# Dynamic convolution with the mixed kernels as stationary operand, 512 pixels streamed, and images pipelined

## The chip, the cores and the metric

The kernel runs on one NeuronCore of a Trainium2 chip. The metric is device time of the whole program, in microseconds (us); a profile is one execution taken by the hardware profiler. TensorE (PE) multiplies matrices into PSUM, PEld is its loading of the stationary operand, VectorE (DVE) and ScalarE (ACT) work element by element, GpSimd (POOL) moves and gathers, SyncE (SP) issues transfers.

## The reference

A vision network of four layers, each a token mixer and a mixture of experts, on 16 images of 64 channels and 32 x 32 pixels, in fp32. The mixer of the last layer is a dynamic convolution: four 3 x 3 kernels are mixed, for each image, by gates that come from the image's mean.

```python
def _L3_conv_ref(x, att_w, weight, bias, gamma, beta, run_mean, run_var):
    pooled = x.mean(axis=(2, 3))
    att = jax.nn.sigmoid(pooled @ att_w.T)
    agg_w = jnp.einsum('bk,koipq->boipq', att, weight)
    agg_b = att @ bias
    out = jax.vmap(conv_one)(x, agg_w) + agg_b[:, :, None, None]      # 3 x 3, padding 1
    inv = gamma / jnp.sqrt(run_var + 1e-05)
    out = (out - run_mean[None, :, None, None]) * inv[None, :, None, None] + beta[None, :, None, None]
    return jax.nn.relu(out)
...
x = x + _L3_conv_ref(_ln_c(x), ...)      # _ln_c: norm over the 64 channels of each pixel
t = _to_tokens(x)
t = t + _L3_ffn_ref(_ln_t(t), ...)       # _ln_t: the same norm, with another eps
```

## The kernel before

The program is a chain of stages, and each stage is a block: every engine has its own list of instructions, engines wait for each other by semaphores, and a barrier ends the block. First come the attention and the deformable layer with the first experts, in one long block; then, in the order of the list `STAGES`, the experts of layer 1, linear attention, the experts of layer 2, the dynamic convolution (`dynamic_conv`, from L1784), and the experts of layer 3. No planner is at work; the order of each engine is the order of the code. Two tensors stay in SBUF throughout: `state`, the residual stream, and `normed`, its normed copy, both 128 pixels on partitions by 128 tiles by 64 channels; an image is 8 tiles.

`layer_norm` (L136) is a block of its own over all 128 tiles: VectorE takes mean, difference and variance in four chunks, ScalarE squares and takes the root, and VectorE scales three chunks and GpSimd one (L160). `dynamic_conv` begins with such a norm, and `image_experts` (L549) begins with the next one.

Inside `dynamic_conv`, a loop over 16 images runs on four engines with single buffers. GpSimd copies the image's 8 tiles twice side by side into `stage` (L1855). TensorE sums the pixels by 8 products with a column of ones (L1866), and transposes the 8 tiles (L1872), so that `image_ps` holds 64 channels twice, on partitions 0 to 63 and 64 to 127. ScalarE copies `image_ps` into the padded `image` three times, shifted by -1, 0 and +1 pixels (L1904); two of the shifts lie on top of each other in the partitions, so that one product covers two horizontal taps. VectorE copies the sums (L1920), TensorE multiplies them by the gate weights (L1877), ScalarE takes the sigmoid (L1909), and VectorE mixes the four kernels into `mix_w` by one scale and three multiply-adds (L1926, L1928), and the biases into `shift` (L1934 to L1939). TensorE then convolves (L1886): for each of the 8 pixel tiles, 6 products with 128 pixels as the stationary operand and 64 columns of `mix_w` streamed; the result has pixels on partitions. VectorE scales it, adds the shift and adds it, cut off at zero, to `state` (L1942, L1945, L1946). The waits named `before(b)` let no engine overwrite what the previous image still needs: the next image is placed only when the convolution of this one is done.

Of the kernel before, what the change touches and what calls it, by code (L numbers as in the profile page):

```python
# [20 lines left out]
N = H * W  # L21
P = 128
# [41 lines left out]
class Chain:  # L64
# [10 lines left out]
    def end(self):  # L75
        assert self.n == self.counted.per, (self.counted.sem, self.n)

# [1705 lines left out]

def dynamic_conv(k, c, w):  # L1784

    nc = k.nc
    name, kernels, side = "dyn", 4, 3
    pairs = 2 * side
    padded = H + side - 1
    layer_norm(k, f"{name}_norm", k.state, k.normed, CHANNEL_LN_EPS)  # L1790
    staged = k.counter("image_staged")
    pooled = k.counter(f"{name}_pooled")
    pool_copied = k.counter(f"{name}_pool_copied")
    gate_ready = k.counter(f"{name}_gate_ready")
    gate_done = k.counter(f"{name}_gate_done")
    transposed = k.counter("image_transposed")
    image_ready = k.counter(f"{name}_image_ready", side)
    weights_ready = k.counter(f"{name}_weights_ready")
    conv_done = k.counter(f"{name}_conv_done")
    conv_taken = k.counter(f"{name}_conv_taken")  # L1800
    shift_ready = k.counter(f"{name}_shift_ready")
    steps = k.counter(f"{name}_steps", 2 * kernels + 2)
    prepared = k.counter(f"{name}_prepared", 0)
    deviation = k.counter(f"{name}_deviation")
    with ExitStack() as ctx:
        kernel_w = k.sbuf(ctx, f"{name}_kernel_w", [P, kernels, pairs, C])
        att_w = k.sbuf(ctx, f"{name}_att_w", [C, kernels])
        biases = k.sbuf(ctx, f"{name}_biases", [P, kernels, C])
        gamma, beta, run_mean, run_var, inv, offset, shift = (
            k.sbuf(ctx, f"{name}_{n}", [P, 1, C])  # L1810
            for n in ("gamma", "beta", "run_mean", "run_var", "inv", "offset", "shift"))
        stage = k.sbuf(ctx, f"{name}_stage", [P, TILES, 2, C])
        image = k.sbuf(ctx, f"{name}_image", [P, 2, padded, W])
        pool = k.sbuf(ctx, f"{name}_pool", [C, P])
        gate = k.sbuf(ctx, f"{name}_gate", [P, kernels])
        mix_w = k.sbuf(ctx, f"{name}_mix_w", [P, pairs, C])
# [629 lines left out]
```

## Time and profile before

| what | value |
|---|---|
| median of 3 runs | 19752.91 us (19737.28 to 19768.85) |
| profiled execution | 19785.53 us, span 19783.7 us |
| PE busy | 14346.3 us (73%), 61092 matmul records |
| DVE busy | 12216.5 us (62%) |
| POOL busy | 10266.8 us (52%) |
| ACT busy | 4817.0 us (24%) |
| TensorE's mean granted clock | 0.741 of 2.4 GHz |

Shares of the span are averages over stages of quite different nature, so a stage is read by a window of its own. The busy digits of the 40 slices (495 us each) show how the span ends:

```profile
PE   5777767777776777777676777767775588987585
DVE  2235775675577467557746755774675488886313
PEclk9867767776776677677767767776776698997555
```

The slices with VectorE at 8 are linear attention, the third last and second last digits are the experts of layer 2 with the norm behind them and the dynamic convolution, and the last one holds the experts of layer 3. An fp32 product appears as two records of PE, an fp32 transpose as one.

### The profile page before, as it was taken

The page shows a single profiled execution, that of the slowest core. Times are in us where ns is not written, and L with a number is a line of the kernel's source. Part 1 is how long each engine was busy: PE and PEld are TensorE (multiplying, and loading weights), DVE is VectorE, ACT ScalarE, POOL GpSimd, SP SyncE. Part 2 cuts the span into 40 slices and gives each one's busy share as a digit, 9 for nine tenths or more (in the row PEclk, how much of TensorE's full clock was granted, in tenths as well). Part 3 has the DMA queues.
Part 4 walks back from the last instruction along what each step waited for, and adds up shares of the span by engine and source line. Part 5 has one row for each costly group of instructions (what it writes and reads, how often), then busy time and mean ns, then how long its engine had stood idle before and what let it go on. Part 6 is the DMA issues. An engine that isn't in the chain of part 4 may idle for free. (4 is left out here: it accounts for less than half of the span.)

```text
span 19783.7 us, 192622 instructions
## 1 busy us (share of the span) xinstructions
PE 14346.3 (73%) x61092; PEld 8864.5 (45%) x61092; DVE 12216.5 (62%) x14402; ACT 4817.0 (24%) x7430; POOL 10266.8 (52%) x10757
## 2 busy tenths in 40 slices
PE   5777767777776777777676777767775588987585
PEld 3455435444543544454354545445442244443362
DVE  2235775675577467557746755774675488886313
ACT  2422222222222222222222222222222222122212
POOL 0047776776777677677767767776774000000000
PEclk9867767776776677677767767776776698997555
DMA  1012332232233223223322322332332000000000
GB/s 37 18 34 70 91 84 55 76 97 60 69 90 87 54 75 96 61 68 86 89 56 76 96 61 68 86 90 55 78 90 58 6 0 0 0 0 2 5 0 13
DMA packets 784006, 1106.72 MB, mean 56 GB/s; under 512 B 472064, under 2 KB 579809, under 8 KB 782253
## 3 DMA queue, kind: packets, MB, share of 16 engines
q0 software_dynamic: 440320, 864.71, 16.8%
q1 hardware_dynamic: 342792, 231.16, 5.0%
q8 instruction: 431, 7.06, 0.2%
q14 instruction: 463, 3.79, 0.1%
HBM read 1048.14 MB, written 49.00 MB: 55 GB/s over the span
## 5 line engine op out<-in xcount | busy, mean ns | idle before, releaser
L1052 POOL DMA_INDIRECT def_patches<-def2a_table,def_index x3136 | 2990.5, 954 | 1112.4 <-issue 922.4
L1052 POOL DMA_INDIRECT def_patches<-def2b_table,def_index x3136 | 2973.8, 948 | 1004.1 <-issue 938.7
L1698 DVE TENSOR_TENSOR def_patches<-def_patches,def_sums_ps 128x1344 f32<-128x1344 f32 (+3 forms) x1408 | 1974.6, 1402 | 2365.0 <-DMA def_patches<-def1b_table,def_index 756.0
L1194 PE MATMUL pre_ps<-pre_work,attn_value 128*32 128x128 f32 x18432 | 3250.6, 335 | 0.0
L1700 DVE TENSOR_REDUCE def_sums_ps<-def_patches 128x336 f32<-128x1344 f32 (+3 forms) x1408 | 3094.7, 2198 | 48.6
L1194 PEld LDWEIGHTS pre_ps<-pre_work,attn_value 128*32 128x32 f32 x18432 | 2265.2, 134 | 775.1 <-issue 560.8
L1184 PE MATMUL pre_ps<-ident,pre_work 128*128 128x128 f32 x9216 | 2028.1, 359 | 557.0 <-ACT pre_work L1432 528.7
L1439 ACT ACTIVATE pre_work<-pre_ps 128x512 f32<-128x512 f32 x2304 | 1375.5, 597 | 4296.7 <-PE pre_ps L1184 4272.8
L1358 PE MATMUL def_wide_ps<-def_off_w,def_image 128*128 128x98 f32 (+4 forms) x12640 | 2275.5, 316 | 3.6 <-ACT def_image L1492 3.6
L1171 PE MATMUL pre_ps<-attn_turned 64*128 64x512 bf16 x2304 | 869.5, 465 | 1861.7 <-DVE attn_low L1605 1626.1
L1605 DVE CUSTOM_DVE_ANT_0 pre_logits<-pre_ps,attn_bias 128x1024 f32<-128x1024 f32 x1152 | 1410.1, 1224 | 1194.3 <-PE pre_ps L1171 759.3
L1358 PEld LDWEIGHTS def_wide_ps<-def_off_w,def_image 128*128 128x128 f32 (+1 forms) x12640 | 1948.6, 214 | 420.3 <-issue 166.7
L1432 ACT ACTIVATE pre_work<-pre_logits,attn_low 128x1024 f32<-128x1024 f32 x1152 | 1319.8, 1146 | 3014.5 <-DVE attn_low L1605 3013.8
L1184 PEld LDWEIGHTS pre_ps<-ident,pre_work 128*128 128x128 f32 x9216 | 1306.4, 179 | 1612.9 <-issue 1456.0
L1052 POOL DMA_INDIRECT def_patches<-def1a_table,def_index x1600 | 1515.4, 947 | 632.4 <-issue 480.6
L1052 POOL DMA_INDIRECT def_patches<-def1b_table,def_index x1600 | 1526.5, 954 | 487.6 <-issue 487.0
L2312 DVE SCALAR_TENSOR_TENSOR lin_depthwise<-lin_wide,lin_depth,lin_depthwise 128x1024 f32<-128x1024 f32 x1152 | 1480.2, 1285 | 41.3
L1052 POOL DMA_INDIRECT def_patches<-def0a_table,def_index x576 | 546.7, 949 | 1517.3 <-DVE def_index L1669 1194.5
L2168 PE MATMUL lin_work<-lin_merged,lin_image 128*128 128x384 f32 (+1 forms) x3328 | 1164.3, 505 | 0.0
L2120 POOL COPY lin_stage<-normed 128x512 f32 x32 | 18.7, 613 | 2136.5 <-PE lin_image_ps L2132 2056.5
L1171 PEld LDWEIGHTS pre_ps<-attn_turned 64*128 64x128 bf16 x2304 | 134.2, 98 | 2130.5 <-DVE attn_low L1605 1825.9
L2168 PEld LDWEIGHTS lin_work<-lin_merged,lin_image 128*128 128x128 f32 (+1 forms) x3328 | 626.9, 194 | 567.7 <-issue 98.4
(327 smaller groups left out, 15323.0 us busy)
## 6 DMA issues: line engine op xcount, KB each, us to landing
attn_bias<-bias_windows SPq DMA_DIRECT2D x576, 240.0 KB
def_patches<-def2a_table,def_index POOLq DMA_INDIRECT x3136
def_patches<-def2b_table,def_index POOLq DMA_INDIRECT x3136
def_patches<-def1a_table,def_index POOLq DMA_INDIRECT x1600
def_patches<-def1b_table,def_index POOLq DMA_INDIRECT x1600
def_patches<-def0a_table,def_index POOLq DMA_INDIRECT x576
def_patches<-def0b_table,def_index POOLq DMA_INDIRECT x576
def_stage<-mid_normed SPq DMA_DIRECT2D x34, 256.0 KB
```

What stands on the lines that cost most here:

```text
L1052: nc.gpsimd.indirect_dma_start(patches[:, n % BUFFERS, (t - first) * s.patch:(t - first + 1) * s.patch], None, v.table[:], bass.IndirectOf ...
L1171: last = nc.tensor.matmul(front[:, halves[half]], turned[rows, 0, h // 2, t * P:t * P + P], turned[rows, 1, h // 2, halves[half]], start=T ...
L1184: last = nc.tensor.transpose(middle[:, j * P:j * P + P], probs[:, i % 2, at * P:at * P + P], c["ident"][:])
L1194: last = nc.tensor.matmul(back[lane:lane + LANE, t * P:t * P + P], value[:, at, h, :], probs_t[:, i % 2, at * P:at * P + P], start=(at == ...
L1358: nc.tensor.matmul(to, image[rows, x, first:first + ROWS, :].rearrange("c h w -> c (h w)"), s.off_w[rows, n, :], start=(n == 0), stop=False)
L1432: nc.scalar.activation(probs[:, unit % 2, :], logits[:, unit % 2, :], ACT.Exp, scale=-1.0, bias=low[:, unit:unit + 1], accum_out=row_sum[: ...
L1439: nc.scalar.activation(probs_t[:, unit % 2, halves[half]], middle, ACT.Copy).then_inc(taken.sem, 1)
L1605: v_.tensor_tensor_reduce(logits[:, unit % 2, :], front, window, -1.0, HUGE, ALU.add, ALU.min, low[:, unit:unit + 1]).then_inc(biased.sem, 1)
L1698: step.then(v_.tensor_tensor(corners, corners, over(shares, one), ALU.mult))
L1700: step.then(v_.tensor_reduce(by_tap, flat.rearrange("p (k f c) -> p k c f", f=4, c=one), AX, ALU.add))
L2168: last = nc.tensor.matmul(to[:, 0:dense], pixels, merged[rows, n, :], start=(n == 0), stop=(n == LIN_PAIRS - 1))
L2312: total = v.scalar_tensor_tensor(to, pixels, weight, to, ALU.mult, ALU.add)
```

## The change

Only `dynamic_conv`, the layout of its weights, and the first line of `image_experts` change.

The operands of the convolution change places. `mix_w` becomes the stationary operand (64 columns), and 512 pixels, half an image, are streamed; the result has channels on partitions, the first half image on partitions 0 to 63 of `conv_ps` and the second on 64 to 127. ScalarE places a fourth copy, shifted by one row, so that 5 products instead of 6 cover the nine taps: three pairs of the left and middle column, one pair out of the right column, and a last one by itself. The first copy also sums its pixels by ScalarE's accumulator, which replaces the pooling products.

With channels on partitions the batch norm and the Relu become one activation with a scale and a bias per partition (`activate`). TensorE transposes the result back, four tiles of 128 (`give_back`), and VectorE adds it to `state`. The norm that opened the experts of layer 3 is now taken image by image behind that addition: mean and difference on VectorE, square on ScalarE, variance on VectorE, root on ScalarE, reciprocal and scaling on VectorE, an image later.

The loop is written out for 16 images, most tiles have two buffers, and each engine's order interleaves neighbouring images: in turn b TensorE transposes image b+1, convolves image b, computes the gate of b+1 and gives back b-1.

```diff
+class Steps:
+    def __init__(self, counter, engine):
+        self.counter, self.engine, self.n = counter, engine, 0
+    def then(self, instruction):
+        self.n += 1
+        instruction.then_inc(self.counter.sem, 1)
+        self.engine.wait_ge(*self.counter.at(self.n))
...
-    layer_norm(k, f"{name}_norm", k.state, k.normed, LN_EPS)
+    if layer < 3:
+        layer_norm(k, f"{name}_norm", k.state, k.normed, LN_EPS)
...
-        kernel_w = k.sbuf(ctx, f"{name}_kernel_w", [P, kernels, pairs, C])
...
+        kernel_w = k.sbuf(ctx, f"{name}_kernel_w", [P, kernels, DYN_PRODUCTS, C])
...
+        stage = k.sbuf(ctx, f"{name}_stage", [P, 2, TILES, 2, C])
+        image = k.sbuf(ctx, f"{name}_image", [P, 2, 2, padded, W])
...
+        mix_w = k.sbuf(ctx, f"{name}_mix_w", [P, 2, DYN_PRODUCTS, C])
+        activations = k.sbuf(ctx, f"{name}_activations", [P, 2, HALF])
...
+        conv_ps = k.psum(ctx, f"{name}_conv_ps", [P, 2, HALF])
+        back_ps = k.psum(ctx, f"{name}_back_ps", [P, HALF])
...
-            staged.open_with(gp)
-            with gp.Fori(0, B) as b:
-                gp.wait_ge(*transposed.before(b))
+            for b in range(B):
+                if b >= 2:
+                    gp.wait_ge(*transposed.at(b - 1))
                 for copy in range(2):
-                    last = nc.gpsimd.tensor_copy(stage[:, :, copy, :], k.normed[:, batch(b), :])
+                    last = nc.gpsimd.tensor_copy(stage[:, b % 2, :, copy, :], k.normed[:, tiles(b), :])
                 last.then_inc(staged.sem, 1)
...
+            def turn(b):
+                pe.wait_ge(*staged.at(b + 1))
+                if b >= 1:
+                    pe.wait_ge(*image_ready.at(4 * b))
                 for j in range(TILES):
                     last = nc.tensor.transpose(image_ps[:, j * P:j * P + P],
...
+                                               stage[:, b % 2, j].rearrange("p a c -> p (a c)"), c["ident"][:])
                 last.then_inc(transposed.sem, 1)
...
+            def attend(b):
+                pe.wait_ge(*pooled.at(b + 1))
+                if b >= 1:
+                    pe.wait_ge(*gate_done.at(b))
+                nc.tensor.matmul(gate_ps[:, 0:kernels], pool[C:P, b % 2:b % 2 + 1].to_broadcast([C, P]), att_w[C:P, :],
+                                 start=True, stop=True).then_inc(gate_ready.sem, 1)
+            def convolve(b, half):
+                if half == 0:
+                    pe.wait_ge(*image_ready.at(4 * (b + 1)))
+                    pe.wait_ge(*weights_ready.at(b + 1))
+                    if b >= 2:
+                        pe.wait_ge(*activated.at(b - 1))
+                for n in range(DYN_PRODUCTS):
+                    rows = slice(0, C if n == DYN_PRODUCTS - 1 else P)
+                    of, first = (0, n) if n < side else (1, 2 * (n - side))
+                    first += half * H // 2
+                    last = nc.tensor.matmul(conv_ps[half * C:half * C + C, b % 2, :], mix_w[rows, b % 2, n, :],
+                                            image[rows, b % 2, of, first:first + H // 2, :].rearrange("c h w -> c (h w)"),
+                                            start=(n == 0), stop=(n == DYN_PRODUCTS - 1))
+                if half == 1:
+                    last.then_inc(conv_done.sem, 1)
+            def give_back(b):
+                pe.wait_ge(*activated.at(b + 1))
+                if b >= 1:
+                    pe.wait_ge(*added.at(b))
+                for j in range(TILES // 2):
+                    last = nc.tensor.transpose(back_ps[:, j * P:j * P + P], activations[:, b % 2, j * P:j * P + P],
+                                               c["ident"][:])
+                last.then_inc(returned.sem, 1)
+            turn(0)
+            attend(0)
+            for b in range(B):
+                if b + 1 < B:
+                    turn(b + 1)
+                convolve(b, 0)
+                if b + 1 < B:
+                    attend(b + 1)
+                if b >= 1:
+                    give_back(b - 1)
+                convolve(b, 1)
+            give_back(B - 1)
...
+            def place(b):
+                act.wait_ge(*transposed.at(b + 1))
+                if b >= 2:
+                    act.wait_ge(*conv_done.at(b - 1))
+                for copy, (x, higher) in enumerate(((1, 0), (0, 0), (2, 0), (2, 1))):
+                    rows = slice(C, P) if copy in (0, 3) else slice(0, C)
                     to, source = shifted(x - side // 2)
...
+                    first = side // 2 - higher
+                    placed = image[rows, b % 2, x // 2, first:first + H, to]
+                    pixels = image_ps[rows].rearrange("c (h w) -> c h w", w=W)[:, :, source]
+                    if copy == 0:
+                        nc.scalar.activation(placed, pixels, ACT.Copy,
+                                             accum_out=pool[rows, b % 2:b % 2 + 1]).then_inc(pooled.sem, 1)
+                        act.sem_inc(image_ready.sem, 1)
+                    else:
+                        nc.scalar.activation(placed, pixels, ACT.Copy).then_inc(image_ready.sem, 1)
+            def open_gate(b):
+                act.wait_ge(*gate_ready.at(b + 1))
+                if b >= 2:
+                    act.wait_ge(*shift_ready.at(b - 1))
+                nc.scalar.activation(gate[:, b % 2, :], gate_ps[:, 0:kernels], ACT.Sigmoid,
+                                     scale=1.0 / N).then_inc(gate_done.sem, 1)
+            def activate(b):
+                act.wait_ge(*conv_done.at(b + 1))
+                act.wait_ge(*shift_ready.at(b + 1))
+                if b >= 2:
+                    act.wait_ge(*returned.at(b - 1))
+                nc.scalar.activation(activations[:, b % 2, :], conv_ps[:, b % 2, :], ACT.Relu,
+                                     bias=shift[:, b % 2:b % 2 + 1], scale=inv[:, 0:1]).then_inc(activated.sem, 1)
+            place(0)
+            open_gate(0)
+            for b in range(B + 2):
+                if 1 <= b <= B:
+                    activate(b - 1)
+                if b + 1 < B:
+                    place(b + 1)
+                    open_gate(b + 1)
+                if b >= 2:
+                    act.wait_ge(*variance.at(b - 1))
+                    nc.scalar.activation(dev[:], var[:], ACT.Sqrt).then_inc(deviation.sem, 1)
+                if 1 <= b <= B:
+                    act.wait_ge(*centred.at(b))
+                    nc.scalar.activation(squares[:], k.normed[:, tiles(b - 1), :], ACT.Square).then_inc(squared.sem, 1)
...
+            def mix(b):
+                dve.wait_ge(*gate_done.at(b + 1))
+                at = b % 2
+                if b >= 2:
+                    dve.wait_ge(*conv_done.at(b - 1))
+                    dve.wait_ge(*activated.at(b - 1))
                 for n in range(kernels):
+                    share = gate[:, at, n:n + 1]
                     if n == 0:
...
+                        mixed = v.tensor_scalar(mix_w[:, at], kernel_w[:, 0], share, None, ALU.mult)
                     else:
...
+                        mixed = v.scalar_tensor_tensor(mix_w[:, at], kernel_w[:, n], share, mix_w[:, at],
                                                        ALU.mult, ALU.add)
                     if n < kernels - 1:
                         step.then(mixed)
                 mixed.then_inc(weights_ready.sem, 1)
...
+                step.then(v.tensor_tensor(by_kernel[:], biases[:], gate[:, at, :], ALU.mult))
+                step.then(v.tensor_reduce(shift[:, at:at + 1], by_kernel[:], AX, ALU.add))
+                v.tensor_tensor(shift[:, at:at + 1], shift[:, at:at + 1], offset[:], ALU.add).then_inc(shift_ready.sem, 1)
+            mix(0)
+            for b in range(B + 2):
+                if b >= 2:
+                    dve.wait_ge(*squared.at(b - 1))
+                    step.then(v.tensor_reduce(var[:], squares[:], AX, ALU.add))
+                    v.tensor_scalar(var[:], var[:], 1.0 / C, LN_EPS, ALU.mult, ALU.add).then_inc(variance.sem, 1)
+                if b + 1 < B:
+                    mix(b + 1)
+                if 1 <= b <= B:
+                    one, of_state = k.normed[:, tiles(b - 1), :], k.state[:, tiles(b - 1), :]
+                    dve.wait_ge(*returned.at(b))
+                    v.tensor_tensor(by_half(of_state), back_ps[:].rearrange("p (t h c) -> p h t c", t=TILES // 2, c=C),
+                                    by_half(of_state), ALU.add).then_inc(added.sem, 1)
+                    dve.wait_ge(*added.at(b))
+                    step.then(v.tensor_reduce(mean[:], of_state, AX, ALU.add))
+                    step.then(v.tensor_scalar(mean[:], mean[:], 1.0 / C, None, ALU.mult))
+                    v.tensor_tensor(one, of_state, over(mean[:], C), ALU.subtract).then_inc(centred.sem, 1)
+                if b >= 2:
+                    one = k.normed[:, tiles(b - 2), :]
+                    dve.wait_ge(*deviation.at(b - 1))
+                    step.then(v.reciprocal(inverse[:], dev[:]))
+                    v.tensor_tensor(one, one, over(inverse[:], C), ALU.mult).then_inc(scaled.sem, 1)
+            dve.wait_ge(*scaled.at(B))
+            step.end()
...
+    taps = [((n, 0), (n, 1)) for n in range(3)] + [((0, 2), (1, 2)), ((2, 2), None)]
+    rows = np.zeros((2, C, DYN_KERNELS, DYN_PRODUCTS, C), np.float32)
+    for n, pair in enumerate(taps):
+        for half, tap in enumerate(pair):
+            if tap:
+                rows[half, :, :, n, :] = weight[:, :, :, tap[0], tap[1]].transpose(2, 0, 1)
```

What stands on TensorE for one image before (`dyn_stage` is the staged image, `dyn_image` the padded one, `dyn_conv_ps` the convolution's result):

```order
L1866 MATMUL dyn_pool_ps<-ones,dyn_stage 64x1 x8
L1870 ISA
L1872 MATMUL dyn_image_ps<-ident,dyn_stage 128x128 x8
L1875 REGISTER_ALU
L1877 MATMUL dyn_gate_ps<-dyn_att_w,dyn_pool 128x4
L1878 ISA
L1886 MATMUL dyn_conv_ps<-dyn_mix_w,dyn_image 128x64 x48
```

And for one image in the middle of the stage now, where a row of `dyn_conv_ps` is half an image and `dyn_back_ps` receives the transposes back:

```order
L1885 MATMUL dyn_image_ps<-ident,dyn_stage 128x128 x8
L1906 MATMUL dyn_conv_ps<-dyn_image,dyn_mix_w 64x512 x5
L1893 MATMUL dyn_gate_ps<-dyn_att_w,dyn_pool 128x4
L1917 MATMUL dyn_back_ps<-ident,dyn_activations 128x128 x4
L1906 MATMUL dyn_conv_ps<-dyn_image,dyn_mix_w 64x512 x5
```

The pooling products are gone, 48 products became 10, and transposes of the next image and of the previous result stand between the convolution's halves.

What stands on ScalarE for one image before, with its two table loads:

```order
L1904 ACT_TABLE_LOAD
L1904 ACTIVATE dyn_image<-dyn_image_ps 64x32x31
L1904 ACTIVATE dyn_image<-dyn_image_ps 64x1024
L1904 ACTIVATE dyn_image<-dyn_image_ps 64x32x31
L1907 REGISTER_ALU
L1909 ACT_TABLE_LOAD
L1909 ACTIVATE dyn_gate<-dyn_gate_ps 128x4
```

And now, from one Relu to the square that ends the turn (`dyn_pool` is the accumulated sum, `dyn_dev` the root of the variance):

```order
L1965 ACTIVATE dyn_activations<-dyn_conv_ps,dyn_shift,dyn_inv 128x512
L1947 ACTIVATE dyn_image,dyn_pool<-dyn_image_ps 64x1024
L1951 ACTIVATE dyn_image<-dyn_image_ps 64x32x31 x3
L1957 ACT_TABLE_LOAD
L1957 ACTIVATE dyn_gate<-dyn_gate_ps 128x4
L1978 ACT_TABLE_LOAD
L1978 ACTIVATE dyn_dev<-dyn_var 128x8
L1981 ACTIVATE dyn_squares<-normed 128x512
```

The copies of image b+1 and its gate now stand between the Relu of image b-1 and its square; the square root brings a table load of its own, and the sigmoid's load stands behind the copies.

## Rows read from the trace of the kernel before

**Rows 1.** one window, the stage: busy us (instructions) by engine, then PEclk, DMA, GB/s

```profile
18630.00:19302.00 672.00, 541.66 (x1952) 444.70 (x1952) 97.35 (x224) 91.80 (x96) 18.71 (x32) 0.50 0.00 0
```

**Rows 2.** timeline of one image: start us, us, engine, line, operation, [idle before]

```profile
18925.61 1.97 PE L1872 MATMUL dyn_image_ps<-ident,dyn_stage 128*128 128x128 f32 x8
...
18927.51 0.59 PE L1877 MATMUL dyn_gate_ps<-dyn_att_w,dyn_pool 64*128 64x4 f32 x2
...
18927.68 1.28 ACT L1904 ACT_TABLE_LOAD   x1 [35.95 <-PE dyn_image_ps L1872]
...
18928.97 3.05 ACT L1904 ACTIVATE dyn_image<-dyn_image_ps 64x992 f32<-64x992 f32 x3
...
18933.33 0.17 ACT L1909 ACTIVATE dyn_gate<-dyn_gate_ps 128x4 f32<-128x4 f32 x1
...
18933.54 0.42 DVE L1926 TENSOR_SCALAR dyn_mix_w<-dyn_kernel_w,dyn_gate 128x384 f32<-128x384 f32 x1 [6.51 <-ACT dyn_gate L1909]
...
18933.99 1.93 DVE L1928 SCALAR_TENSOR_TENSOR dyn_mix_w<-dyn_kernel_w,dyn_gate,dyn_mix_w 128x384 f32<-128x384 f32 x3
```

**Rows 3.** timeline at the stage's two ends, and the norm behind it

```profile
18625.34 1.87 DVE L1832 MEMSET dyn_image<- 128x2176 f32 x1 [9.26 <-PEq L223]
...
18630.09 1.16 POOL L1855 COPY dyn_stage<-normed 128x512 f32 x2 [18.36 <-PEq L39]
...
19331.19 10.12 DVE L160 TENSOR_TENSOR normed<-normed,moe_norm_inv 128x2048 f32<-128x2048 f32 x3
...
19331.24 5.72 POOL L160 TENSOR_TENSOR normed<-normed,moe_norm_inv 128x2048 f32<-128x2048 f32 x1 [109.89 <-DVE moe_norm_inv L194]
```

**Rows 4.** groups by line, VectorE, early stages: busy us, mean ns, idle before

```profile
L1616 DVE TENSOR_TENSOR pre_state<-pre_ps,pre_state 128x512 f32<-128x512 f32 x33 | 22.8, 691 | 192.2 <-PE pre_ps L1281 152.0 <-PE pre_ps L1278 40.3
...
L1538 DVE TENSOR_REDUCE pre_mean<-pre_state 128x8 f32<-128x512 f32 x48 | 32.9, 686 | 67.4 <-DMA pre_state<-in_x 64.5 <-DVE def_share L1674 0.4
...
L1539 DVE TENSOR_SCALAR pre_mean<-pre_mean 128x8 f32<-128x8 f32 x64 | 12.0, 188 | 2.2
```

**Rows 5.** groups by line, all engines, from 18000 us to the end

```profile
L1886 PE MATMUL dyn_conv_ps<-dyn_mix_w,dyn_image 128*128 128x64 f32 (+1 forms) x1536 | 474.3, 446 | 126.8 <-issue 126.8
...
L2312 DVE SCALAR_TENSOR_TENSOR lin_depthwise<-lin_wide,lin_depth,lin_depthwise 128x1024 f32<-128x1024 f32 x48 | 61.7, 1285 | 1.7
...
L186 DVE TENSOR_TENSOR normed<-state,moe_norm_mean 128x2048 f32<-128x2048 f32 x8 | 17.8, 2286 | 0.1
...
L1939 DVE TENSOR_TENSOR dyn_shift<-dyn_shift,dyn_offset 128x64 f32<-128x64 f32 x16 | 3.6, 224 | 0.6
...
L2288 ACT ACTIVATE lin_divisor<-lin_work,lin_eps 128x512 f32<-128x512 f32 x8 | 5.5, 687 | 25.0 <-PE lin_work L2209 25.0
...
L2281 ACT ACTIVATE lin_queries<-lin_work 128x512 f32<-128x512 f32 x4 | 2.4, 597 | 9.1 <-PE lin_work L2193 9.1
```

**Rows 6.** groups by line, ScalarE, early stages

```profile
L1432 ACT ACTIVATION_READ_ACCUMULATOR pre_work<-pre_logits,attn_low 128x1 f32 x1010 | 189.2, 187 | 0.0
...
L1407 ACT ACTIVATE pre_logits<-pre_stage 128x512 f32<-128x512 f32 x45 | 28.3, 629 | 451.1 <-DVE pre_stage L1540 451.1
```

**Rows 7.** timeline, TensorE: four 512-column products at either clock

```profile
17327.90 3.69 PE L2209 MATMUL lin_work<-lin_queries,lin_heads 128*128 128x512 f32 x8 [0.76 <-ACT lin_queries L2281]
...
19458.04 7.19 PE L481 MATMUL moe_hid<-moe_tokens,moe_w_now 65*128 65x512 f32 x8 [2.60 <-ACT moe_tokens L508]
```

**Rows 8.** windows of 3 us in two other stages, columns as in rows 1

```profile
17357.00:17360.00 3.00, 2.00 (x5) 0.38 (x4) 2.97 (x3) 0.69 (x1) 0.00 (x0) 1.00 0.00 0
...
17363.00:17366.00 3.00, 1.71 (x8) 0.86 (x9) 0.46 (x1) 0.59 (x1) 0.00 (x0) 0.75 0.00 0
...
19458.00:19461.00 3.00, 2.96 (x4) 1.42 (x5) 0.00 (x0) 1.21 (x1) 0.00 (x0) 0.50 0.00 0
...
19470.00:19473.00 3.00, 1.56 (x5) 0.36 (x4) 0.00 (x0) 1.25 (x2) 0.00 (x0) 0.91 0.00 0
```

**Rows 9.** the page's groups: a product whose output has 32 partitions

```profile
L1194 PE MATMUL pre_ps<-pre_work,attn_value 128*32 128x128 f32 x18432 | 3250.6, 335 | 0.0
```

More of the change, by code:

```diff
@@ L1795, in dynamic_conv @@
[L1795 to L1804, printed above, removed]
@@ L1805, in dynamic_conv @@
-    with ExitStack() as ctx:
-        kernel_w = k.sbuf(ctx, f"{name}_kernel_w", [P, kernels, pairs, C])
[L1807 to L1816, printed above, removed]
-        scaled = k.sbuf(ctx, f"{name}_scaled", [P, TILES, C])
-        pool_ps = k.psum(ctx, f"{name}_pool_ps", [C, HALF])
+    staged, transposed, pooled, gate_ready, gate_done, image_ready, weights_ready, shift_ready = (
+        k.counter(f"{name}_{n}") for n in ("staged", "transposed", "pooled", "gate_ready", "gate_done", "image_ready",
+                                           "weights_ready", "shift_ready"))
@@ L1859, in _ @@
         def _(pe):
-            for s in (pooled, gate_ready, transposed, conv_done):
-                s.open_with(pe)
-            with pe.Fori(0, B) as b:
-                pe.wait_ge(*staged.now(b))
-                pe.wait_ge(*pool_copied.before(b))
-                for j in range(TILES):
-                    last = nc.tensor.matmul(pool_ps[:, 0:1], stage[:, j, 0, :], c["ones"][:, 0:1],
-                                            start=(j == 0), stop=(j == TILES - 1))
-                last.then_inc(pooled.sem, 1)
-                pe.wait_ge(*image_ready.before(b))
+            def turn(b):
+                pe.wait_ge(*staged.at(b + 1))
+                if b >= 1:
+                    pe.wait_ge(*image_ready.at(4 * b))
@@ L1878, in _ @@
-                pe.wait_ge(*image_ready.now(b))
-                pe.wait_ge(*weights_ready.now(b))
-                pe.wait_ge(*conv_taken.before(b))
-                for j in range(TILES):
-                    for n in range(pairs):
-                        y, x = divmod(n, 2)
-                        rows = slice(0, P if x == 0 else C)
-                        last = nc.tensor.matmul(
-                            conv_ps[:, j, :],
-                            image[rows, x, j * ROWS + y:j * ROWS + y + ROWS, :].rearrange("c h w -> c (h w)"),
-                            mix_w[rows, n, :], start=(n == 0), stop=(n == pairs - 1))
@@ L1932, in _ @@
                 mixed.then_inc(weights_ready.sem, 1)
-                step.then(v.tensor_scalar(shift[:, 0, :], biases[:, 0], gate[:, 0:1], None, ALU.mult))
-                for n in range(1, kernels):
-                    step.then(v.scalar_tensor_tensor(shift[:, 0, :], biases[:, n], gate[:, n:n + 1], shift[:, 0, :],
-                                                     ALU.mult, ALU.add))
-                step.then(v.tensor_tensor(shift[:], shift[:], inv[:], ALU.mult))
-                v.tensor_tensor(shift[:], shift[:], offset[:], ALU.add).then_inc(shift_ready.sem, 1)
@@ L1954, in dynamic_conv_weights @@
+            dve.wait_ge(*scaled.at(B))
+            step.end()
+    for counter in (staged, transposed, pooled, gate_ready, gate_done, weights_ready, shift_ready, conv_done, activated,
+                    returned, added, centred, squared, variance, deviation, scaled):
+        counter.used(B)
+    image_ready.used(4 * B)
 def dynamic_conv_weights(a, d):
```

101 lines of the change are left out of this document (37 added, 64 removed).

## The prediction

> **What bounds the kernel now.** I read the busy row of the 40 slices first: the dynamic convolution lies almost at the end, and there TensorE is busy for eight to nine tenths while its clock stays at half. The window over the stage says it in one row [rows 1]: of 672 us TensorE is busy 541.66 and its weight loads 444.70, VectorE only 97.35 and ScalarE 91.80, and the granted clock is 0.50, the lower level of 1.2 GHz. So 16 images take 42 us each, and the engines take turns instead of working side by side. The groups by line then tell which work it is: the convolution's products hold TensorE for 474.3 us [rows 5]. They are 1536 records for 768 products, since an fp32 product leaves two; each streams only 64 columns and costs 474.3/1536 = 0.31 us, about what its own weight load takes. Last I read the timeline of one image and of the stage's two ends [rows 2, 3]: GpSimd's first staging copy starts at 18630.09, the norm that opens the last expert layer ends at 19331.19 + 10.12 = 19341.31. These 711.2 us are what the change rewrites.
>
> **The change, part by part.** (1) Convolution: per image 96 records of 64 columns become 10 products, 20 records, of 512 columns. Eight such records take 3.69 us at the higher clock and 7.19 us at the lower [rows 7], 0.46 or 0.90 each with the tail shared out. One image's convolution costs 9.2 or 18.0 us instead of 474.3/16 = 29.6. The 8 transposes stay (1.97 us at the low clock [rows 2]), the gate's product stays (0.59), the 16 pooling products go, 4 transposes back come (half of 1.97). TensorE then needs about 21 us an image at the low clock, and about 11 at the high one, where I let transposes shrink as the long products do.
>
> (2) Which clock? In the expert stage a stream of 512-column products starts at 0.50 and is granted more some 12 us later [rows 8], the windows at 19458 and 19470; in the linear-attention stage a TensorE busy for 2.00 of 3 us holds 1.00, and loses it after a stretch of short products [rows 8], the windows at 17357 and 17363. At the low clock the new stage keeps TensorE busy without a gap, which should raise it; at the high one it streams about 9 of 12 to 13 us. I take the high clock after the first image.
>
> (3) Then TensorE is not the bound, and the next loop is ScalarE to VectorE and back. By the order of the instructions, one gate leads to the next through: 0.04 us to VectorE [rows 2]; mixing, one scale of 320 elements (0.39, between the 0.35 that 384 elements at 0.42 give in proportion and the 0.42) and three multiply-adds of 0.55 (618 ns for 384 and 1285 for 1024 make 1.04 ns an element [rows 2, 5]), 2.15 with gaps; three tiny shift operations at about 0.18 (188 ns for 8 elements, 224 for 64 [rows 4, 5]), 0.54; the residual addition out of PSUM 0.69, the sum 0.69, its scaling 0.19 [rows 4], the subtraction, taken as the addition's 0.69, 2.44 with gaps; the square on ScalarE 0.63 + 0.03 [rows 6]; the Relu of the next image, 597 ns plain and 90 more for each per-partition operand (687 against 597 [rows 5]), 0.83 with its gap; the four copies that place the image after it, 3.05 for three [rows 2] plus 0.99, plus 0.19 to read the accumulator that now gives the pooling [rows 6], 4.25; the table for the sigmoid 1.28 and the gate 0.17 [rows 2], 1.48 with gaps. The sum is 12.4 us. What ties it together is ScalarE's queue: while the square waits for the subtraction, the next image's Relu and copies stand behind it, though their products are long done. TensorE waits beside this loop, for the mixed weights and for the first placed copy, with the second half of the convolution queued behind, and has 1.5 us to spare in each period. The second table load, for the square root, is issued while ScalarE waits for the subtraction, and costs nothing: that cover is 5 us long. GpSimd's staging copies (1.16 us an image) now fall beside VectorE's mixing: the norm's three VectorE passes took 10.12 us beside GpSimd's 5.72 us, and would take 3 x 2.286 alone [rows 3, 5], so 0.57 us is lost for each of GpSimd's; the cost lies between 0 and 0.66, I take 0.3. The period is 12.7 us.
>
> By the Trainium skill ("ScalarE: Activation LUTs", section "What ACT_TABLE_LOAD costs") a switch of tables costs its 1283 ns and a drain of about 1380 ns besides. In this trace no drain shows: the three copies end at 18932.02 and the gate behind the load starts at 18933.33 [rows 2], 1.31 us for load and all. By the page each period would be 1.4 us longer, a rival below.
>
> (4) The start. From the staging copy: 1.2 staging, 2.0 transposes, 4.2 placing, 1.5 table and gate make the first gate at 9.1 with its waits, weights at 11.3. Image 0's convolution begins at the low clock, is raised some 12 us in, and ends near 26. The gates of images 2 and 3 follow at about 32 and 43: up to there no square root comes between, so no table is reloaded. The 12 others follow at 12.7: last gate at 195. Behind it: the square and Relu of the two images before (6.9), four transposes back (0.6), the last half of the last convolution (4.6), Relu 0.8, back 0.6, addition to square 3.1, variance, root and scaling about 2.5: 19 us. The stage ends 214 us after its start.
>
> (5) The norm that opened the last expert layer (its part of the 711.2 is about 39 us) is gone, as its work is in the 214; a second image buffer doubles the clearing ahead of the stage, 1.87 us more [rows 3], and the fold of the batch norm gets as much shorter as its one extra operation is long. Saved: 711.2 - 214 - 2 = 495 us. The profiled execution took 19785.53 (span 19783.7), so 19290.5 is left; it lies 32.6 us over the median of the runs, 19752.91, so on that footing the forecast is **19258 us**. The constants' loads keep their number (seven, now one value or a few to a partition; I count a microsecond to either side), and nothing ahead of this stage changes.
>
> **The rivals.** (a) The clock swings: in each image the streams break off for transposes, the gate and a wait for the first placed copy, 2 us twice, and rows of this case show the grant lost in such stretches [rows 8]. At the mean of both levels TensorE needs about 16 us and is the bound: 12 x 3.3 more, 19298. For it: short products and transposes ran at 0.50 through all of the old stage [rows 1]; against it: 2.00 busy of 3 held the clock. (b) The clock never rises, since no stream is longer than 9 us before transposes break it: TensorE's 21 us set the pace, 11 + 16 x 21 + 7 = 354, saved 355: 19398. Against it: the engine would be busy all the time. (c) Each table load in the loop first empties the engine and costs as much again: 13 x 1.28 more, 19275; the 1.31 us of the old stage speak against it. (d) The change doesn't pipeline: one wait makes the images go one after another. In series and at the low clock an image is 2.0 + 4.2 + 1.5 + 2.7 + 18.0 + 0.8 + 1.0 + 2.4 + 0.7 + 2.1 = 35 us, the stage about 570, saved 140: 19613. Against it: every buffer on this way is doubled, except the one for turned images, which is free once the copies are made. (e) Slower: products that write only the upper 64 partitions of PSUM at an offset stream slower than the rows show. There are 320 records in the stage: the gain of 495 us is eaten once each costs 1.55 us more than its 0.46, and at 2.2 us a record the time is 19258 + 320 x 1.74 = 19815. Against it: products with 32-partition outputs in four places cost a mean of 335 ns for 128 columns [rows 9], and I see no slow kind among them.
>
> **How the numbers follow.** Forecast 0.58, (a) 0.22, (b) 0.13, (c) 0.04, (d) 0.02, (e) 0.01. The forecast's own range comes from its unknowns: 12 to 13.7 us a period (GpSimd's cost 0 to 0.66, half a microsecond of unseen gaps) makes 19245 to 19275, and runs spread by 16 us to either side (19737.28 to 19768.85 before): 19225 to 19290. To hold 8 in 10 the range must take in (a): **19220 to 19345**; (b) is left out, and (d) and (e). Some 40 us, 0.2%, is what a measurement of this kernel can tell from no change; every case but (e) is well beyond it: faster 0.98, same 0.01, slower 0.01.
>
> **What would show it.** In the profile after: 20 records of convolution per image 0.43 to 0.46 apart, PEclk near 1.00 from the second image on; ScalarE's gates 12 to 13 us apart, TensorE with short waits for weights and for the first placed copy; one table load of 1.28 us between the copies and the gate, with nothing else; no block norm ahead of the last expert layer; the stage some 215 us long. A PEclk of 0.50 with records 0.85 apart makes (b) right, one between them (a). A long wait of one engine in every image, longer than 5 us, would break the loop that I summed.

## The result, and the profile after

The changed kernel takes 19267.39 us (median, 19257.4 to 19275.71), beside 19760.88 us of the kernel before on the same chip (19737.28 to 19776.75): a ratio of 0.9751 with a 95% interval of 0.9734 to 0.9768. The forecast was 19258 us, in a range of 19220 to 19345. The profiled execution took 19270.19 us (span 19268.3), 515.3 us less than that of before.

In the profile after, line 1885 turns an image, 1893 is the gate's product, 1906 the convolution, 1917 turns back; 1947 and 1951 place the four copies, 1957 is the gate, 1965 the Relu, 1978 the square root, 1981 the square; 1997 to 2006 mix weights and shift, 2012 to 2029 add and normalize. First the timeline at the stage's two ends (start us, us, engine, line, operation, [idle before]), the answer to [rows 3]:

```profile
18616.24 3.69 DVE L1846 MEMSET dyn_image<- 128x4352 f32 x1 [6.45 <-PEq L238]
...
18621.79 2.28 POOL L1875 COPY dyn_stage<-normed 128x512 f32<-128x512 f32 x4 [16.36 <-SPq L1817]
...
18825.88 0.69 DVE L2029 TENSOR_TENSOR normed<-normed,dyn_inverse 128x512 f32<-128x512 f32 x1
```

The stage runs from 18621.79 to 18825.88 + 0.69 = 18826.57: 204.8 us, where it took 711.2 us. That is 506.4 of the 515.3 us; 2.0 came ahead of it (from the constants' first DMA to the staging copy 11.74 us, 13.75 before), and most of the rest lies in earlier stages, which the change doesn't touch.

Windows over the stage and in it (the columns are those of [rows 1], which the last one answers):

```profile
18632.00:18636.00 4.00, 2.57 (x3) 0.75 (x4) 1.63 (x5) 3.25 (x5) 0.94 (x2) 0.50 0.00 0
18636.00:18640.00 4.00, 4.00 (x8) 1.01 (x6) 0.00 (x0) 0.00 (x0) 0.00 (x0) 0.74 0.00 0
18640.00:18644.00 4.00, 4.00 (x11) 1.31 (x10) 2.43 (x7) 0.17 (x1) 0.00 (x0) 1.00 0.00 0
...
18672.00:18684.00 12.00, 12.00 (x37) 4.09 (x36) 6.40 (x15) 8.45 (x12) 1.52 (x2) 1.00 0.00 0
...
18720.00:18732.00 12.00, 11.04 (x35) 3.97 (x34) 6.42 (x15) 8.18 (x12) 1.17 (x2) 1.00 0.01 1
...
18744.00:18756.00 12.00, 12.00 (x33) 4.06 (x32) 6.95 (x15) 7.65 (x11) 1.17 (x2) 0.86 0.00 1
...
18621.80:18826.00 204.20, 184.22 (x544) 66.08 (x544) 102.17 (x240) 125.55 (x170) 20.25 (x32) 0.94 0.00 1
```

TensorE's records fell from 1952 to 544, and its clock is at 1.00 from the first image on, with one dip near 18744. VectorE and ScalarE do more than in the window of before (102 and 126 us, with the norm now among it), but beside TensorE. Note the windows with TensorE busy 12.00 of 12.00: they look like the bound of the whole stage, and the experiments below show that they aren't. TensorE's own timeline says why it is full there:

```profile
18690.51 4.65 PE L1906 MATMUL dyn_conv_ps<-dyn_image,dyn_mix_w 128*64 128x512 f32 x10
...
18701.58 4.65 PE L1906 MATMUL dyn_conv_ps<-dyn_image,dyn_mix_w 128*64 128x512 f32 x10
```

In this part it goes from image to image in 11.07 us, while the gates come 11.87 to 11.89 us apart. The first gates had come faster (10.25 to 11.07 us apart), so that mixed weights lay ready ahead of TensorE: those of image 2 were mixed at 18653.55, and its convolution began at 18657.28. Each image uses up 0.8 us of this lead; when it is gone, near 18717, TensorE begins to wait about 0.9 us in most images, as in the window at 18720.

One period, from gate to gate, weight loads left out:

```profile
18722.47 0.17 ACT L1957 ACTIVATE dyn_gate<-dyn_gate_ps 128x4 f32<-128x4 f32 x1
18722.67 1.28 ACT L1978 ACT_TABLE_LOAD   x1
18722.68 0.39 DVE L1997 TENSOR_SCALAR dyn_mix_w<-dyn_kernel_w,dyn_gate 128x320 f32<-128x320 f32 x1 [5.38 <-ACT dyn_gate L1957]
18723.10 1.73 DVE L1999 SCALAR_TENSOR_TENSOR dyn_mix_w<-dyn_kernel_w,dyn_gate,dyn_mix_w 128x320 f32<-128x320 f32 x3
...
18724.93 4.62 PE L1906 MATMUL dyn_conv_ps<-dyn_image,dyn_mix_w 128*64 128x512 f32 x10
...
18724.93 1.17 POOL L1875 COPY dyn_stage<-normed 128x512 f32<-128x512 f32 x2 [10.98 <-PE dyn_image_ps L1885]
18725.13 0.43 DVE L2006 TENSOR_TENSOR dyn_shift<-dyn_shift,dyn_offset 128x1 f32<-128x1 f32 x1
...
18725.48 0.68 DVE L2019 TENSOR_TENSOR state<-dyn_back_ps,state 128x512 f32<-128x512 f32 x1
...
18726.91 0.17 DVE L2023 TENSOR_SCALAR dyn_mean<-dyn_mean 128x8 f32<-128x8 f32 x1
18727.12 0.69 DVE L2024 TENSOR_TENSOR normed<-state,dyn_mean 128x512 f32<-128x512 f32 x1
...
18727.84 0.63 ACT L1981 ACTIVATE dyn_squares<-normed 128x512 f32<-128x512 f32 x1 [3.67 <-DVE normed L2024]
...
18728.38 0.76 ACT L1965 ACTIVATE dyn_activations<-dyn_conv_ps,dyn_shift,dyn_inv 128x512 f32<-128x512 f32 x1
...
18729.16 1.02 ACT L1947 ACTIVATE dyn_image<-dyn_image_ps 64x1024 f32<-64x1024 f32 x1
...
18730.45 0.38 PE L1893 MATMUL dyn_gate_ps<-dyn_att_w,dyn_pool 64*128 64x4 f32 x2 [0.90 <-ACT dyn_image L1947]
...
18733.33 1.28 ACT L1957 ACT_TABLE_LOAD   x1
...
18734.62 0.17 ACT L1957 ACTIVATE dyn_gate<-dyn_gate_ps 128x4 f32<-128x4 f32 x1
```

Read it by starts, since an instruction can begin before the listed end of the one ahead: gate to mix 0.21, mix 2.07 (to the shift's start at 18724.75), shift 0.73, add to square 2.36, square 0.54, Relu 0.78, copies 4.17, load 1.29: 12.15 us. ScalarE has nothing to do but wait for 3.67 us ahead of the square, VectorE for 5.38 ahead of the mix, TensorE for 0.90 ahead of the gate's product. In the second half of the stage, while GpSimd still copies, gates stand 12.14 to 12.32 us apart (once 12.68, at the clock's dip); where a copy doesn't meet VectorE on this way, and in the last two periods, which have no copies, 11.88.

### The profile page after: what moved, and what is told of

The parts are those of the page before. It is cut to its first block and busy times, and to the rows that moved or that the text cites. A ratio compares the mean times of both kernels' runs of the same rounds, so it can differ in the third digit from the quotient of the medians.

```text
span 19268.3 us, 189405 instructions
## 1 busy us (share of the span) xinstructions
PE 13999.0 (73%) x59684; PEld 8489.4 (44%) x59684; DVE 12187.9 (63%) x14401; ACT 4841.9 (25%) x7498; POOL 10262.2 (53%) x10756
```

## Experiments

Theory: the loop of ScalarE and VectorE sets the period, with TensorE's 11.07 us just below it. Rival: TensorE is the bound, as its full windows say. Stage lengths are from GpSimd's first copy to the last operation of the norm. Each of the first seven kernels ran once, so their stages are compared and not their whole times.

**The sigmoid's table loaded early.**

```diff
  nc.scalar.activation(dev[:], var[:], ACT.Sqrt).then_inc(deviation.sem, 1)
+ if b + 2 < B:
+     nc.scalar.activation(early[:], gamma[:, 0:1], ACT.Sigmoid)
```

> A Sigmoid of one column is put right behind the norm's square root, so that the load of the sigmoid table falls into ScalarE's wait for the subtraction and no longer stands between the four copies and the gate. Theory (the loop of ScalarE and VectorE sets the period, 11.88 us without and 12.15 with GpSimd's copy beside it, and TensorE's 11.06 us an image lie just below): the loop loses one load of 1.28 us and comes to 10.6 to 10.9 us, less than TensorE needs, so TensorE becomes the bound: gates 11.0 to 11.2 us apart in the second half of the stage, TensorE without gaps, the stage 10 to 12 us shorter than the 204.8 us of the changed kernel (193 to 195). Rival 1 (TensorE has been the bound all along, since the windows show it busy in 12.00 of 12.00 us): gates stay 11.9 to 12.2 us apart, stage 203 to 206. Rival 2 (the load is hidden already or the load is paid again before the gate): unchanged too, but with two loads of 1.28 us an image still ahead of the gate or three loads an image.

ScalarE's timeline of this kernel (1958 is the gate, 1981 the early sigmoid), then a window of it:

```profile
18700.83 2.89 ACT L1952 ACTIVATE dyn_image<-dyn_image_ps 64x992 f32<-64x992 f32 x3
18704.22 0.17 ACT L1958 ACTIVATE dyn_gate<-dyn_gate_ps 128x4 f32<-128x4 f32 x1 [0.51 <-PE dyn_gate_ps L1894]
...
18705.94 1.28 ACT L1981 ACT_TABLE_LOAD   x1
18707.23 0.20 ACT L1981 ACTIVATE dyn_early<-dyn_gamma 128x1 f32<-128x1 f32 x1
18709.33 0.63 ACT L1984 ACTIVATE dyn_squares<-normed 128x512 f32<-128x512 f32 x1 [1.89 <-DVE normed L2027]
```

```profile
18700.00:18712.00 12.00, 12.00 (x37) 4.24 (x36) 6.31 (x16) 9.42 (x15) 1.70 (x3) 1.00 0.00 1
```

The load went under the wait (3.67 down to 1.89), and the gate now waits 0.51 for TensorE instead of for its own table. Every gate from the fourth on stands 11.07 or 11.08 us behind the last, and the stage takes 195.0 us. So the loop was the bound, and TensorE is now. Its full windows can't tell the two cases apart, since it takes 11.07 us an image in both; the gates can, which come at its pace here and at 11.88 before.

**Four of five products.** The loop over products ends one earlier.

```diff
- for n in range(DYN_PRODUCTS):
+ for n in range(DYN_PRODUCTS - 1):
...
-     start=(n == 0), stop=(n == DYN_PRODUCTS - 1))
+     start=(n == 0), stop=(n == DYN_PRODUCTS - 2))
```

> The convolution leaves out the last of its five products (the tap at row 2, column 2), so TensorE has 16 records of 512 columns an image in place of 20: 4 x 0.43 = 1.7 us less at the high clock, 11.06 down to 9.35 us. Theory (loop of ScalarE and VectorE is the bound): gates stay 11.9 to 12.2 us apart, TensorE waits 1.7 us longer for each image's weights and transposes, and the stage is shorter by only what the first two images and the last one save, 2 to 6 us of 204.8. Rival (TensorE is the bound): gates 10.2 to 10.5 us apart and the stage 23 to 27 us shorter (about 180). A third possibility: with TensorE idle 2.7 us of each 12, its granted clock falls for some windows and the period goes above 13 us.

A window in the middle of this stage:

```profile
18740.00:18752.00 12.00, 9.19 (x30) 3.60 (x30) 6.79 (x15) 7.82 (x11) 1.60 (x2) 1.00 0.00 0
```

In this window TensorE is busy 9.19 of 12.00 us, and from the fifth on the gates still stand 11.87 to 12.52 apart; the stage takes 201.3 us, 3.4 less, 3.2 of them in the first three periods. Some 15% of TensorE's work went and the period did not shrink. The upper end, 12.52, lies above the 12.2 expected: in such a period the staging copy falls beside VectorE's mixing, whose three multiply-adds take 1.95 us in place of 1.73, with 0.56 for the 0.15 of the operation behind them. The clock falls in five places, to 0.50 to 0.80 in 3-us windows, but no period reaches 13 us.

**Both edits.**

> Both edits: the sigmoid table loaded early and four of five products (the tap at row 2, column 2 is left out). Theory: the loop without its load, 10.6 to 10.9 us, is again longer than TensorE's 9.35 us, so gates stand 10.6 to 10.9 us apart (up to 11.2 beside GpSimd's copy) and the stage takes 184 to 189 us. Rival (TensorE is the bound): the same time as with four products alone. If the early load alone gave 11.1 us and this gives 10.7, the order loop, TensorE, loop is shown.

The gates stand 10.58 to 10.60 apart from the fourth on (once 10.87), and the stage takes 182.1 us, a little below the range. With TensorE relieved, the early load gives its whole 1.28 us (11.88 less 10.59 is 1.29), of which only 0.81 showed where TensorE stood in the way. Loop, TensorE, loop: the order is shown.

**The norm as a block again.** The norm's instructions leave the loop, and the block norm behind the stage runs for this layer too.

```diff
- if layer < 3:
-     layer_norm(k, f"{name}_norm", k.state, k.normed, LN_EPS)
+ layer_norm(k, f"{name}_norm", k.state, k.normed, LN_EPS)
```

> The norm of this layer is taken out of the image loop and done as one block behind it, as before the change; all else of the change stays. Theory: the loop loses no instruction that it waits for except mean, subtraction and square (2.2 us) and both table loads (no square root now stands between two gates, so the sigmoid table stays), so TensorE's 11.06 us bind; the image part falls from 204.8 us to about 175 to 188 us, and the norm block behind it costs the 39 us that it cost before: 10 to 26 us longer in all than the changed kernel. Rival (folding the norm in was free, because the loop is not the bound): the image part stays 195 to 205 us (less the tail of 5 us), and the whole is 30 to 39 us longer.

Last addition of the stage, first and last operation of the norm, VectorE's timeline:

```profile
18798.94 0.69 DVE L2008 TENSOR_TENSOR state<-dyn_back_ps,state 128x512 f32<-128x512 f32 x1 [5.41 <-PE dyn_back_ps L1916]
18800.17 8.86 DVE L196 TENSOR_REDUCE moe_norm_mean<-state 128x32 f32<-128x2048 f32 x4 [0.53 <-PEq L1816]
...
18828.62 10.12 DVE L175 TENSOR_TENSOR normed<-normed,moe_norm_inv 128x2048 f32<-128x2048 f32 x3
```

The gates stand 11.07 apart; the image part ends 190.5 us after its start at 18609.15, the norm at 18838.74, 229.6 us. Folding the norm in is worth 24.8 us: it saves a block of 39.1 us and costs 14.3 in the loop. The image part missed its range, to 188, by 2.5 us; the period and the whole are as the theory has them.

**Old operands, pipelined.**

```diff
...
- last = nc.tensor.matmul(conv_ps[half * C:half * C + C, b % 2, :], mix_w[rows, b % 2, n, :],
-                         image[rows, b % 2, of, first:first + H // 2, :]...
+ for j in range(half * TILES // 2, half * TILES // 2 + TILES // 2):
...
+     last = nc.tensor.matmul(conv_ps[:, b % 2, j * C:j * C + C],
+                             image[rows, b % 2, of, first:first + ROWS, :]...,
+                             mix_w[rows, b % 2, n, :],
```

> The images stay pipelined and the norm stays in the loop, but the convolution goes back to pixels as the stationary operand and 64 streamed columns of kernel: 40 products of 64 columns an image, 80 records, in place of 10 products of 512. The result then lies in the layout of pixels, so the kernel does not compute the reference; the work behind it is unchanged. Theory: records of about 0.31 us as in the stage before the change at the low clock give 24.8 us, with the transposes and the gate product at the low clock about 28.7 us an image: TensorE is the bound, and the stage takes 440 to 490 us. If the denser stream raises the clock for these records too, each image takes about 16 to 19 us and the stage 260 to 310. Rival (the gain comes from pipelining and the folded norm, not from the operands): the stage stays below 230 us.

TensorE's timeline (1907 is the convolution), then the window over one period:

```profile
18770.45 9.96 PE L1907 MATMUL dyn_conv_ps<-dyn_mix_w,dyn_image 128*128 128x64 f32 x40
18780.34 1.97 PE L1885 MATMUL dyn_image_ps<-ident,dyn_stage 128*128 128x128 f32 x8
```

```profile
18722.40:18744.90 22.50, 22.50 (x96) 20.62 (x95) 6.15 (x15) 8.44 (x11) 1.17 (x2) 0.50 0.00 0
```

The gates stand 22.46 us apart, and the stage takes 374.4 us. TensorE is the bound and the clock stays at 0.50, as the theory says, but the time missed both of its ranges: a record takes 9.96/40 = 0.249 us, where 0.31 was taken from before. (There, products of 128 and of 64 rows take turns; here four in five have 128. Whether that is the reason wasn't tried.) The rival, below 230 us, is out.

**New operands, one image after another.**

```diff
- turn(0)
- attend(0)
  for b in range(B):
-     if b + 1 < B:
-         turn(b + 1)
+     turn(b)
+     attend(b)
...
-     place(b + 1)
-     open_gate(b + 1)
+     place(b)
+     open_gate(b)
```

> Operands and folded norm as in the change, but one image after another: every engine works on image b to its end before the next begins (GpSimd's copies still run ahead). Theory: the chain of one image is transposes, copies, gate with its table load, mix, 20 records, Relu, transposes back, add, mean, subtraction, square, variance, root, scaling. At the high clock that is about 24 us, at the low one 32 to 35 us; with TensorE idle for most of each image I expect the low clock: stage 520 to 570 us. If the clock stays high: 370 to 400 us. Rival (operands alone make the gain): stage below 230 us.

The stream of one image in TensorE's timeline, then windows of 3 us in this and the next image:

```profile
18775.06 11.85 PE L1906 MATMUL dyn_conv_ps<-dyn_image,dyn_mix_w 128*64 128x512 f32 x20 [6.04 <-issue]
```

```profile
18777.00:18780.00 3.00, 3.00 (x4) 0.72 (x4) 0.00 (x0) 0.00 (x0) 0.00 (x0) 0.50 0.00 0
18780.00:18783.00 3.00, 3.00 (x7) 0.75 (x6) 0.00 (x0) 0.00 (x0) 0.00 (x0) 0.93 0.00 0
...
18795.00:18798.00 3.00, 0.18 (x1) 0.09 (x1) 0.00 (x0) 2.96 (x4) 0.00 (x0) 0.50 0.00 0
```

The gates stand some 25.0 and 26.2 us apart in turn, and the stage takes 413.1 us: between the two forecasts, because in every image the clock rises within the stream, some 5 us in here and some 3 us in the next (0.50 to 18804, 0.85 behind it, with a start at 18801.22), and falls again in the pause, so 20 records take 11.85 and 10.7 us in turn, neither 9.2 nor 18. This is the prediction's rival (a), and what keeps it away in the changed kernel is the next image's work in the pause.

**More copies on GpSimd.**

```diff
+ if b >= 1:
+     gp.wait_ge(*staged.at(b))
+ for more in range(4):
+     nc.gpsimd.tensor_copy(extra[:, more], k.normed[:, tiles(b), :])
  for copy in range(2):
```

> GpSimd makes four more copies of each image into a tile that nobody reads, ahead of the two that it made already: six copies of about 0.6 us an image, 3.5 us in place of 1.17. Nothing waits for the four but GpSimd's own two. Theory (the 0.3 us by which the gates of the changed kernel stand further apart while GpSimd still has copies to make, 12.15 in place of 11.88, come from VectorE being slowed by GpSimd's copies): VectorE's mix, shift and subtraction meet two to three times as much of it, and the gates stand 12.4 to 13.0 us apart until GpSimd's last copy, then 11.88; the stage is 4 to 12 us longer than 204.8. Rival (the 0.3 us come from elsewhere): gates 12.15 apart as before, the stage 205 to 208 us, the first gate being up to 2.4 us later.

The timeline of VectorE and GpSimd in one period:

```profile
18724.64 0.68 DVE L2024 TENSOR_TENSOR state<-dyn_back_ps,state 128x512 f32<-128x512 f32 x1
18725.36 0.69 DVE L2027 TENSOR_REDUCE dyn_mean<-state 128x8 f32<-128x512 f32 x1
...
18725.72 3.20 POOL L1878 COPY dyn_extra<-normed 128x512 f32<-128x512 f32 x4 [6.90 <-PE dyn_image_ps L1890]
18726.08 0.27 DVE L2028 TENSOR_SCALAR dyn_mean<-dyn_mean 128x8 f32<-128x8 f32 x1
18726.39 1.04 DVE L2029 TENSOR_TENSOR normed<-state,dyn_mean 128x512 f32<-128x512 f32 x1
```

In the middle of the stage the gates stand 12.60 to 12.74 apart, behind the last copy 11.87; the stage takes 210.1 us from the first of the extra copies, 5.3 more. So the 0.3 us are GpSimd's. The rows also show which instructions pay: the subtraction, with both inputs in SBUF, takes 1.04 us in place of 0.69, and a tiny scaling 0.27 in place of 0.17, while the reduction beside it stays at 0.69. The Trainium skill has a rule that bears on this ("SBUF — State Buffer", section "Who interferes with whom"): an instruction of VectorE with two SBUF inputs contends with GpSimd's reads, a reduction on trn2 doesn't; the rows of the subtraction and the reduction agree. Why the scaling, with one tensor as its input, pays too wasn't tried.

**The fastest whole version, timed.** The early table load alone, and the changed kernel again, both timed beside the kernel before on one chip.

> The kernel with the sigmoid table loaded early once more, now timed beside the kernel before on one chip, as the fastest whole version found so far. Its stage took 195.0 us against 204.8 us of the changed kernel, so I expect a median 10 us below that of the changed kernel on this chip: a ratio to the kernel before of 0.9745 to 0.975, where the changed kernel has about 0.975. The difference of 0.05% is less than such medians can tell.

> The changed kernel on the same chip as the two others, for the comparison: ratio to the kernel before 0.975, stage 204 to 206 us, gates 11.88 to 12.3 us apart.

Stages of 195.0 and 204.7 us, again. Medians 19261.2 us (ratio 0.9741, interval 0.9725 to 0.9757) and 19261.85 us (0.9742, 0.9726 to 0.9758): the 9.7 us are in the stage, but the whole kernel's time doesn't show them, and the median 10 us lower that was expected isn't there. In the two profiles the stage begins at 18619.7 and at 18600.9 us: the stages ahead of it, the same in both kernels, differ by more than the gain.

## Why the prediction was near, and where it missed

By its own steps. **What bounds the kernel before**, TensorE with short records at half clock, in series: each part was real, and neither explains the gain alone. The new operands without pipelining bring 711.2 to 413.1, pipelining with the old operands to 374.4, both to 204.8. Either one has the folded norm, five products and no pooling products with it; of these only the norm was taken out by itself, and it is worth 24.8.

**(1)** This held: there are 20 records an image, 0.43 us apart at the high clock (ten in 4.62 us with the last one's tail), and TensorE takes 11.07 an image, where 11 was forecast.

**(2)** The level was right, the rise mis-sized and its reason incomplete. The clock rose some 5 us into the first convolution (from 18633.43 on), not 12. And a TensorE without gaps isn't what raised it: with the old operands it was busy 22.50 of 22.50 us and stayed at 0.50, with the new ones busy 4.00 of 4.00 it went to 1.00. So, in pipelined kernels, the order of operands brought the clock with it. The two streams differ in their records and in their weight loads (20.62 of 22.50 us busy with the old operands, 4.09 of 12.00 with the new); what in them raises the clock stays open.

**(3)** The loop, its members and their order held, the sum was mis-sized: 12.7 forecast, 12.15 measured. Every term is 0.02 to 0.12 us too long (the shift with GpSimd's share 0.73 for 0.84, that share 0.27 for 0.3): I added a gap to each duration, where an instruction can start before the listed end of the last. The square shows it (0.63 listed, the Relu 0.54 behind its start, 0.66 forecast). TensorE's slack was taken at 1.5 us in each period and is 0.8 to 1.1, so less of the loop's time can be won back than its terms say; and for the first half of the stage TensorE doesn't wait at all, as it has the lead of the first images to work off, which the forecast left out. The root's load is hidden, as forecast. On the sigmoid's load (rival c) the rows agree with those of before: it starts at 18733.33, the gate behind it at 18734.62, and the early load gives back 1.29, not the 2.66 us that the Trainium skill states for a switch with its drain ("ScalarE: Activation LUTs", section "What ACT_TABLE_LOAD costs"); the measurement decides here.

**(4)** The first gate comes at 8.7 us (9.1 forecast), those of images 2 and 3 at 29.4 and 40.5 (32 and 43), the last at 185.8 (195), and the tail takes 19 us (19). The faster clock gave 2.5 us, the shorter period 7.

**(5)** The norm went as forecast. The setup missed in sign: clearing did grow, to 3.69 us, but the wait ahead of it shrank from 9.26 [rows 3] to 6.45 us, and the fold behind it took 1.0 us less, where no change was forecast. The setup ended 2.0 us shorter, where 2 longer was forecast. The profiles show what goes with the shorter wait: the seven loads of constants moved 1.05 MB before and 0.66 MB now, and the DMA engines, busy for some 8 us after the first issue before, are done in about 4. That this is the whole cause wasn't tried.

**The sum** came within 10 us partly by luck, as errors cancelled. The stage and the setup were some 13 us better than forecast, and the stages that the change doesn't touch were another 6 us shorter in this profile. Against that, the 32.6 us by which the profiled execution of before lay over its median were carried over to after, whose profiled execution lies only 2.8 us over its own. On the profile's own footing the forecast was 19290.5 for 19270.19, too high; on the median's 19258 for 19267.39, too low.

**The rivals**: (a) occurred only as the one dip near 18744, and (b) not at all; both were seen in full as the kernel was taken apart, the swing in series and the lasting 0.50 with old operands. (c) is out by the rows above, (d) by periods of 12 us, (e) by records of 0.43 us in both halves. One sign in the list was too strict: VectorE does wait longer than 5 us in every image (5.38), as a member of the loop, and that broke nothing.

## What to carry to other kernels

In a pipelined stage, find the bound by taking work away from one engine at a time: a TensorE busy in 12.00 of 12.00 us was not the bound of the stage here, only working off a lead, and moving one table load was worth 0.8 us a period until TensorE became the bound. Compare an engine's own step from image to image with that of the loop, over the whole stage and not in one window. Gains of a new operand order and of pipelining don't simply add up: the granted clock stayed near 1.00 only with both, at 0.50 with the old operands, and swung in series. Sum a loop by starts of instructions, not by durations and gaps, and take no offset between one profile and a median over to another kernel.

## What the hardware showed that was not expected

A nearly gapless stream of 64-column fp32 products was left at half clock for a whole stage (0.50, some 22.5 us an image without a pause), while the 512-column ones of the same pipeline came to 1.00 within about 5 us. What in the two streams makes the difference is open.

The clock at 1.00 dips where TensorE has begun to wait. The changed kernel shows one such dip in the stage (near 18744, a period of 12.68; its second profile has the same period at the same image), four of five products five of them, both edits one and more copies two, all in stretches where TensorE waits in most images. In the three profiles in which it streams without a wait in the middle of the stage (the early table load twice, the norm as a block) there is none. Why only some of the waits are followed by a dip stays open.
